# All tiles of the edge sort placed by TensorE instead of some by scatters, and gathers limited to eight groups ahead of the sums

**Profile.** How to read it: one execution, slowest core, us unless ns; L and a number is a source line. 1 busy time by engine, 2 the same in 40 slices (tenths; PEclk the granted TensorE clock), 3 DMA queues, 4 the chain that set the end, 5 groups by cost and what they waited for, 6 DMA issues and landing times.

```text
span 833.0 us, 23631 instructions
## 1 busy us (share of the span) xinstructions
PE 756.9 (91%) x8071; PEld 550.9 (66%) x8073; DVE 769.9 (92%) x2547; ACT 660.4 (79%) x1659; POOL 494.0 (59%) x510
## 2 busy tenths in 40 slices
PE   4889999999999979999899999999999998998994
PEld 3844555555554667777777777777777777776773
DVE  7989999999998788999999999899999999998995
ACT  2157878787885367998898898898889889988998
POOL 2024343343431777777777777777777777777750
PEclk9959999999999999999999999999999999999998
DMA  2001010110113257788787778778787877877883
GB/s 78 2 27 40 28 39 29 31 36 28 41 35 98 66 177 224 243 251 244 230 251 230 246 247 249 236 229 249 236 248 244 248 236 239 253 242 226 243 253 142
DMA packets 78147, 139.44 MB, mean 167 GB/s; under 512 B 16864, under 2 KB 17900, under 8 KB 78028
## 3 DMA queue, kind: packets, MB, share of 16 engines
q1 hardware_dynamic: 62476, 110.50, 39.4%
q0 software_dynamic: 15552, 27.43, 14.2%
HBM read 86.04 MB, written 51.83 MB: 166 GB/s over the span
## 4 chain that ended last, share of the span: by engine, by line
DVE 39%; POOL 19%; PE 17%; issue 15%; ACT 6%; DMA 4%; POOLq 0%; ACTq 0%; SPq 0%; DVEq 0%
POOL xg L526 19%; DVE stats L1001 7%; DVE sel L985 5%; PE bank L659 5%; DVE rest L983 5%; DVE oh_s L890 4%; DVE xl L988 4%; DVE h L994 3%; DMA xg<-in_x,table 3%; DVE oh_t L892 3%; ACT y L1108 2%; PE bank L736 2%; PE bank L552 2%; ACT same_hi L1052 2%; DVE place_at L867 1%
## 5 line engine op out<-in xcount | busy, mean ns | idle before, releaser
L526 POOL DMA_INDIRECT xg<-in_x,table x417 | 414.5, 994 | 147.5 <-issue 111.5
L1108 ACT ACTIVATE y<-h,shift,rstd 128x128 f32<-128x128 f32 x784 | 321.5, 481 | 20.8 <-DVE shift L1012 20.7
L736 PE MATMUL bank<-wT,aggT 128*128 128x128 f32 x1568 | 229.1, 290 | 0.0
L736 PEld LDWEIGHTS bank<-wT,aggT 128*128 128x128 f32 x1568 | 191.7, 193 | 27.7 <-issue 11.6
L708 PE MATMUL bank<-sel,rest 128*128 128x385 bf16 (+25 forms) x708 | 184.0, 261 | 0.0
L706 PE MATMUL bank<-sel,xg 128*128 128x385 bf16 (+25 forms) x708 | 176.9, 263 | 3.3 <-DVE xl L988 3.1
L710 PE MATMUL bank<-sel,xl 128*128 128x385 bf16 (+25 forms) x708 | 175.0, 261 | 0.0
L478 POOL DMA_INDIRECT place_scratch<-word_col,place_row x69 | 71.9, 1041 | 130.9 <-DVE place_row L881 107.6
L1001 DVE BATCH_NORM_STATS2 stats<-h 128x6 f32<-128x256 f32 x392 | 147.9, 418 | 0.2
L994 DVE TENSOR_TENSOR h<-bank,xt 128x512 f32<-128x512 f32 x196 | 133.7, 682 | 7.6 <-PE bank L736 6.8
L659 PE MATMUL bank<-oh_t,oh_s 128*128 128x417 bf16 x644 | 129.4, 346 | 6.2 <-ACT oh_s L1072 0.8
(11 more groups left out here) (156 smaller groups left out, 742.4 us busy)
## 6 DMA issues: line engine op xcount, KB each, us to landing
xt<-in_x SPq DMA_DIRECT2D x195, 256.0 KB
out<-y SPq DMA_DIRECT2D x195, 256.0 KB, 3.2
xg<-in_x,table POOLq DMA_INDIRECT x417
hi_row<-hi_scratch SPq DMA_DIRECT2D x50, 128.0 KB
place_scratch<-word_col,place_row POOLq DMA_INDIRECT x69
place_scratch<-scattered SPq DMA_DIRECT2D x1, 417.0 KB, 3.6
scattered<-place_scratch SPq DMA_DIRECT2D x1, 417.0 KB, 3.0
src_rows<-in_src SPq DMA_DIRECT2D x1, 192.0 KB
```

Source lines behind the costliest of these rows:

```text
L526: nc.gpsimd.indirect_dma_start(out=xg[:, m, k], out_offset=None, in_=x, in_offset=bass.IndirectOffsetOnAxis(ap=table[:, period * LISTS + k ...
L736: last = nc.tensor.matmul(OUT[u % RO][:, nodes[j]], aggT[:, u % RO, nodes[j]], wT[:], start=False, stop=True, skip_group_check=True)
L1108: nc.scalar.activation(y[:, u, j], h[:, u, j], ACT.Identity, bias=shift[:, u, j:j + 1], scale=rstd[:, u, j:j + 1]).then_inc(s_y, 1)
```

**Old kernel.**

| What | Before |
|---|---|
| median of the runs, us | 835.76 |
| the profiled execution's own time, us | 834.91 |
| its span, us | 833.0 |
| busy over the span: TensorE, VectorE, ScalarE, GpSimd, us | 756.9, 769.9, 660.4, 494.0 |
| first scatter starts, last scatter starts, us | 52.0, 244.4 |
| scatters: number, busy us, mean ns | 69, 71.9, 1041 |
| busy in the sort, 180 to 220 us: TensorE, VectorE, ScalarE, us of 40 | 38.30, 37.34, 31.82 |
| busy in the main stage, 500 to 600 us: TensorE, VectorE, ScalarE, GpSimd, us of 100 | 94.09, 96.56, 87.83, 76.84 |
| granted TensorE clock, mean over the span | 0.977 |

**Task.**

```python
messages = jnp.einsum('ei,oi->eo', x[col], W) + b        # col = dst
out = jax.ops.segment_sum(messages * agg_weight, row,    # row = src
                          num_segments=x.shape[0])
x = _layernorm(x + out, axis=-1)
```

**Modification.** Every tile of the sort is placed by TensorE (`BY_PE` is 16 in all batches but the last, which has 7 tiles). The scatters, their table in HBM, the row numbers `place_row` that VectorE computed for them, and the two OR operations that joined the tables are removed. The gather of group `g` now waits, from the ninth group on, until the sums of group `g - 8` are done. The age comparison by a sigmoid on ScalarE is in both kernels.

```diff
-    BY_PE = [13] * (B - 3) + [13, BC, C - (B - 1) * BC]
-    SCATTERS = C - sum(BY_PE)
+    BY_PE = [BC] * (B - 1) + [C - (B - 1) * BC]
...
+    AHEAD = 8
...
-            blank = place_scratch[0:P * NB].rearrange("(p t) w -> p (t w)", p=P)
-            sp.wait_ge(s_blank, 1)
-            sp.dma_start(blank, scattered[:].rearrange("p t w -> p (t w)")).then_inc(s_blanked, 16)
...
-            sp.wait_ge(s_scatter, 16 * SCATTERS)
-            sp.dma_start(scattered[:].rearrange("p t w -> p (t w)"), blank).then_inc(s_scattered, 16)
...
-            pool.wait_ge(s_blanked, 16)
-            for k in range(B - 1):
-                pool.wait_ge(s_row, k + 1)
-                pool.nop(nofuse=True)
-                for i in range(BY_PE[k], BC):
-                    nc.gpsimd.indirect_dma_start(
-                        out=place_scratch, out_offset=bass.IndirectOffsetOnAxis(ap=place_row[:, k, i:i + 1], axis=0),
-                        in_=word_col[:, k * BC + i], in_offset=None).then_inc(s_scatter, 16)
...
                     for turn, k in enumerate(mine):
-                        if period >= RX:
-                            if turn == 0 or k not in LAST_IN[u % SPAN_G]:
-                                pool.wait_ge(s_sum, (period - RX) * SPAN_G + (FIRST[k + 1] - 1) // GN + 1)
+                        if g >= AHEAD:
+                            if turn == 0:
+                                pool.wait_ge(s_sum, g - AHEAD + 1)
                             elif turn == 1:
-                                at_least(pool, s_out, g - RX * SPAN_G - 1)
+                                at_least(pool, s_out, g - AHEAD - 1)
                             pool.nop(nofuse=True)
...
-                if k < B - 1:
-                    dve.wait_ge(s_slot, 2 * k + 2)
-                    V.scalar_tensor_tensor(place_row[:, k], slot[:, q], float(NB), t_now[:, q], ALU.mult, ALU.add
-                                           ).then_inc(s_row, 1)
...
-            dve.wait_ge(s_place, C - SCATTERS)
-            dve.wait_ge(s_scattered, 16)
+            dve.wait_ge(s_place, C)
             i1, i2 = tab1.bitcast(i32), tab2.bitcast(i32)
-            other1, other2 = (scattered[:, :, w].bitcast(i32) for w in range(2))
-            V.tensor_tensor(i1, TABLES[0][:, 0:NB].bitcast(i32), other1, OR).then_inc(s_dec1, 1)
+            V.tensor_copy(tab1, TABLES[0][:, 0:NB]).then_inc(s_dec1, 1)
...
-                after(V.tensor_tensor(i2[:, c], i2[:, c], other2[:, c], OR))
```

More of the change, by code:

```diff
@@ L3, with gnn_resnorm_kernel @@
 from contextlib import ExitStack
-def gnn_resnorm_kernel(nc, x, src, dst, W, b, agg_weight, hi_scratch, place_scratch, out, most=128):
+def gnn_resnorm_kernel(nc, x, src, dst, W, b, agg_weight, hi_scratch, out, most=128):
     f32, i32 = mybir.dt.float32, mybir.dt.int32
@@ L160, in gnn_resnorm_kernel @@
         t_now = sb("t_now", [P, 2, BC])
-        place_row = sb("place_row", [P, B, BC], i32)
         most_wide = sb("most_wide", [HI, P])
-        scattered = sb("scattered", [P, NB, 2])
         turned = turn[:].rearrange("p a k r -> p (a k r)")
@@ L268, in gnn_resnorm_kernel @@
         s_slot = sem("s_slot")
[L269 to L273, removed]
         s_oh = sem("s_oh")
@@ L346, in rounds @@
                         stage(g, g % R, g // R, g // SPAN_G, g // SPAN_G % RX, g // SPAN_G // RX)
-        assert R % SPAN_G == 0 and max(WIDTH) <= GN
+        assert R % SPAN_G == 0 and AHEAD < RX * SPAN_G and max(WIDTH) <= GN
         block = ctx.enter_context(nc.Block())
@@ L413, in _ @@
             with sp.Else():
-                sp.wait_ge(s_place, C - SCATTERS)
+                sp.wait_ge(s_place, C)
                 def load(g, u, n, period, m, mn):
@@ L441, in _ @@
             nc.gpsimd.memset(ones[:], 1.0).then_inc(s_made, 1)
-            nc.gpsimd.memset(scattered[:], 0.0).then_inc(s_blank, 1)
             nc.gpsimd.iota(iota_hi[:], [[1, HI], [0, 2]], base=0, channel_multiplier=0,
@@ L485, in _ @@
             with pool.If(flag):
-                pool.wait_ge(s_place, C - SCATTERS)
+                pool.wait_ge(s_place, C)
                 nc.gpsimd.memset(xg1[:], 0.0).then_inc(z_init, 1)
@@ L1075, in _ @@
             lagging(clip, second_word)
-            act.wait_ge(s_place, C - SCATTERS)
+            act.wait_ge(s_place, C)
             nc.scalar.copy(tab2, TABLES[1][:, 0:NB]).then_inc(s_dec2, 1)
@@ L1130 @@
     args.append(nc.dram_tensor("hi_scratch", (slots,), _mybir.dt.bfloat16, kind="Internal").ap())
-    args.append(nc.dram_tensor("place_scratch", (128 * (441 + 400), 2), _mybir.dt.float32, kind="Internal").ap())
     args.append(nc.dram_tensor("out_0", inputs['x'].shape, _mybir.dt.float32, kind="ExternalOutput").ap())
```

**Effect.** New time over old: 1.0205, so slower.

| What | Before | After |
|---|---|---|
| median of the runs, us | 837.03 (830.85 to 838.85) | 853.08 (851.07 to 856.23) |
| the profiled execution's own time, us | 834.91 | 856.11 |
| its span, us | 833.0 | 854.4 |
| decoding of the table starts, us | 262.74 | 284.39 |
| first gather starts, us | 266.21 | 287.70 |

The kernel became slower: the ratio of after to before is 1.0205, with a 95% interval of 1.0178 to 1.0232, which on 837 us is 14.9 to 19.4 us more. The median of before is now that of ten runs, hence 837.03.

What follows compares the result with a forecast made beforehand. It took the sort's pace to be VectorE's round, TensorE possibly becoming the limit, and the main stage GpSimd's back-to-back gathers. 835.8 + 16 (tiles) - 2 (`place_row`) + 3 (corrections) = 853 us; predicted 852.5 us, range 846 to 860.

Steps and rivals of the forecast that it cites:

- Three more tiles cost about 0.70 us a batch: Sort stage: placing sixteen tiles instead of thirteen lengthens a batch from 8.50 to 9.20 us, 16 us over 23 batches.
- The sample: Sort batch after `own` at 247.99 in the kernel before: sixteen tiles placed, no scatter, next `own` 9.20 us later.
- If TensorE becomes the limit: Sort stage: TensorE, busy 38.30 of 40 us, may add 0.1 to 0.3 us a batch, 2 to 7 us.
- `place_row`, the row numbers for the scatters, leaves VectorE: Sort stage: removing this VectorE operation gives back about 0.1 us a batch, 2 us in all.
- The wait for the last scatter saves nothing: End of the sort: no gain from removing this wait, since decoding begins straight after TensorE's last placement.
- A gather limit of eight groups rarely binds: Main stage: a limit never reached at sixteen groups should rarely bind at eight, costing 0 to 3 us.
- The rival: Main stage: sooner gathers remove VectorE's 10.1 us waits; sort costs 14; about 838 us. Chances: faster 0.05, within 0.5% 0.05.
- Its 3 us: Last addition in the forecast sum; the ranges named were TensorE 2 to 7 us and gather limit 0 to 3.

**Why the prediction was right, and where a term of it was off.**

The main cause of the measured outcome: 69 more tiles are placed by matmul in the sort, TensorE sets the sort's pace, and in the steady part a batch with three tiles more grows from 8.50 to about 9.45 us. In the two traces the table's decoding starts 21.65 us later, of which the nineteen steady batches make 17.8 us; everything behind it takes as long as before (566.8 and 566.7 us from the first gather to the end). The change to the sort alone, with the old gather waits, took 855.44 us against 836.61 before; the gather limit alone took 836.81 us. With the placements of three tiles a batch cut to 16 of 417 columns on TensorE, and nothing else changed, a batch fell from 9.44 to 9.00 us and the time to 845.18 us.

- *Three more tiles cost about 0.70 us a batch, as the one batch of sixteen in the trace of before shows: 16 us.* The direction and most of the size were right; in the steady part it was 0.95 us. The sample was read rightly, 9.20 us with VectorE never waiting, but it was VectorE's price and not TensorE's. TensorE places the last part of a batch only after the next batch's ranks: in the sample it placed seven tiles left from a batch of thirteen and eight of the sixteen, fifteen in all, where a steady batch has sixteen. These are its placements in the trace of before (two matmuls a tile):

```profile
247.97 2.65 PE L659 MATMUL bank<-oh_t,oh_s 128*128 128x417 bf16 x14
...
251.85 1.58 PE L659 MATMUL bank<-oh_t,oh_s 128*128 128x417 bf16 x8
...
254.59 1.58 PE L659 MATMUL bank<-oh_t,oh_s 128*128 128x417 bf16 x8
...
257.05 5.66 PE L659 MATMUL bank<-oh_t,oh_s 128*128 128x417 bf16 x30
```

  TensorE's round there took 9.08 us (247.97 to 257.05), VectorE's 9.20, so VectorE was just the slower. With sixteen tiles in every batch TensorE's round takes 9.44 us and VectorE's would take 9.00: the order is turned round.
- *If TensorE becomes the limit, add 0.1 to 0.3 us a batch.* It is the limit, and the batch took 0.25 us more than the sample. With three tiles of each batch cut to 16 columns on TensorE only, and VectorE's and ScalarE's work whole, the batch fell to 9.00 us. With twelve buffers in place of eight for the one-hot tiles, VectorE's wait of 0.29 us moved from the buffers to the ranks, and the batch stayed at 9.44 us. So with the three tiles nearly free on TensorE a batch costs 0.50 us more than before, at VectorE's pace, and their placement on TensorE adds the other 0.45.
- *`place_row`, the row numbers for the scatters, leaves VectorE, 0.1 us a batch, 2 us back.* This term failed. VectorE was relieved of 0.2 us a batch: with `place_row` between, `oh_hiT` starts 0.30 us after `slot`, without it 0.09, and VectorE's round without waits is 9.20 and 9.00 us. The rows of before and then of after:

```profile
249.11 0.18 DVE L873 SCALAR_TENSOR_TENSOR slot<-place_at,beyond 128x16 f32<-128x16 f32 x1
249.32 0.18 DVE L881 SCALAR_TENSOR_TENSOR place_row<-slot,t_now 128x16 int32<-128x16 f32 x1
249.41 0.48 DVE L855 TENSOR_SCALAR oh_hiT<-hi_row,part_half 128x1024 bf16<-128x1024 bf16 x1
```

```profile
204.38 0.18 DVE L851 SCALAR_TENSOR_TENSOR slot<-place_at,beyond 128x16 f32<-128x16 f32 x1
204.47 0.48 DVE L833 TENSOR_SCALAR oh_hiT<-hi_row,part_half 128x1024 bf16<-128x1024 bf16 x1
```

  But none of it came back. With thirteen tiles placed and the scatters left out altogether, and `place_row` with them, a batch still took 8.50 us: VectorE had been waiting 0.54 us for TensorE's ranks and now waited 0.61, and some 0.2 us more among its one-hot tiles.
- *The wait for the last scatter saves nothing.* Right: the decoding follows TensorE's last placement in both kernels, after the same 0.89 us of idle time on VectorE.
- *A gather limit of eight groups rarely binds: 0 to 3 us.* Right, at the low end: 0.9997 of the time before, with an interval of 0.9975 to 1.0019. The gathers follow each other with 0.30 us between, before and after, and no gap is longer than 0.31. The rival, that gathers held nearer to the sums would land sooner and save VectorE's waits, falls with it: those waits were 10.1 us before and 11.6 us with the limit alone.

The sum of the prediction, 835.8 + 16 - 2 + 3 = 853 us, meets the measured 853.08 us partly by luck. Its 3 us are not divided between the two ranges that it names, 2 to 7 us for TensorE and 0 to 3 for the gather limit, and by the traces the sort alone grew by 21.65 us. The timed runs ask for less, 14.9 to 19.4 us for the whole change and 16.6 to 22.1 us for the sort alone. The start of the decoding varies: it was at 262.74 and 264.55 us in two traces with the sort of before, and at 282.67 to 284.39 us in three with sixteen tiles a batch. The means of these, 263.65 and 283.41 us, lie 19.8 us apart, within the second interval and just above the first.

Most of this spread arises in the first batches and goes with TensorE's granted clock. In the trace of the changed kernel the clock was 0.50 (the level of 1.2 GHz) from 48 to 60 us, and the first batch took 14.00 us; with the old gather waits it was 1.00 (2.4 GHz) there, and the first batch took 12.93. That is 1.07 of the 1.21 us between their starts of the decoding. With the gather limit alone the clock, risen to 1.00, fell again to a mean of 0.57 from 64 to 72 us, after 4 us in which TensorE was busy for 2.28; the second and the third batch took 9.17 and 8.91 us there and 7.89 and 8.46 in the trace of before, where it stayed at 1.00. From 100 to 260 us it was 1.00 in all these traces. The 21.65 us compare two traces with the same 0.50 from 48 to 60 us. Why the clock fell again in one and not in the other, and why the medians of the whole change lie only 16.05 us apart, is not settled.

On how the limit could have been read earlier: TensorE's busy time was no help. It was 38.30 of 40 us in the sort before, 38.81 of 40 after, and 38.52 of 40 with the placements narrowed, when it was no longer the limit. The Trainium skill, in "Perfetto Trace Analysis", section "Identifying the Most-Contended Engine", says that the busy share of matmuls is not a good measure of how close a kernel is to the peak, because pipelined matmuls look smaller in the trace, and that the rate of matmul work and the share of time in weight loads are the ones to use. These traces agree that the busy share misleads. For finding the limit of this sort the weight loads don't help either: they were busy 21.36 of 40 us before, 21.56 after and 21.46 with the placements narrowed. What told the limit was the releaser of VectorE's waits and the run that took columns from TensorE alone.

**What to carry to other kernels.**

When a trace holds one sample of the new shape, it is worth more than a sum of durations, but count on each engine what lies between its two marks: work that lags by a batch makes the first sample cheap on that engine. Here VectorE waited once in every round of the loop, and 0.2 us of work moved off it returned nothing, while three more tiles on TensorE, which released that wait, were paid nearly in full: 0.95 us a batch for placements of about 1.1 us by their starts. A wait alone doesn't clear an engine, though: TensorE, too, paused in every round, for a sigmoid of ScalarE, and still set the pace. A wait that only changes its place when its buffers grow was not about the buffers.

**What the runs showed of the hardware that was not expected.**

Beside GpSimd's scatters some of VectorE's writes of the 128x128 one-hot tiles are recorded as longer: 337 ns on average, against 308 to 311 ns in kernels without scatters, while the writes of 128x417 stayed at 325 to 329 ns.

In the batch from 239.48 us on, three of the thirteen writes took 0.45 to 0.48 us, each 0.5 to 0.6 us after a scatter began, and the other ten 0.29 to 0.31. Since these operations overlap, little of it reached VectorE's own pace: the first eleven of these tiles started over 4.69 us (241.30 to 245.99), and over 4.62 us without scatters (190.82 to 195.44). The Trainium skill, in "SBUF — State Buffer", section "Who interferes with whom", tells of a port pair that VectorE and GpSimd share under an exclusive lock; that this is what lengthened the writes no run here shows.
